# A message-passing layer on one core: sums of messages held feature-wise in SBUF, from one kind of matmul to another

## The diff under test

The sums are kept in SBUF as `aggT`, with features on the partitions and nodes along the free axis. In `sums`, the message tile (128 edges by 128 features, fp32) becomes the stationary side and a one-hot tile of 42 columns, fp32 too, moves; there are sixteen such matmuls for each block, and no split of the messages into parts. VectorE adds the block's 4 by 42 columns to `aggT` at the window's position (`add_sums`), and the DRAM array with its clearing, its accumulating transfers, its loads and the turns of its rows is gone. ScalarE clears `aggT` at the end of the preparation. The copy of the counts (`evac_adj`) moves from ScalarE to VectorE. TensorE does the sums between the second and third quarter of the second product. In the node stage the parts `Ta_hi` and `Ta_lo` are taken from `aggT`; the part of W3 is split by GpSimd, the last of four node products of the edge stage comes after the loop, and the turns of the counts are spread one to a row.

```diff
-            def clear_sums(r):
-                act.dma_start(agg_dram[r * P:(r + 1) * P, :], zeros).then_inc(zero_agg, 16)
+            def clear_sums(c0, c1):
+                half = (c1 - c0) // 2
+                a.copy(agg_flat[:, c0:c1].rearrange("p (q n) -> p q n", q=2),
+                       zeros[:, 0:half].rearrange("p (q n) -> p q n", q=1).to_broadcast([P, 2, half])).then_inc(agg_clear, 1)
...
+            act.wait_ge(m_out, 2 * R)
+            act.sem_inc(turn, 1)
+            clear_sums(R * D, KD * NW)
+            for r in range(R):
+                if r >= ZE:
+                    act.wait_ge(m_out, 2 * R + r - ZE + 1)
+                    act.sem_inc(turn, 1)
+                clear_sums(r * D, (r + 1) * D)
...
-                        wait(agg_summed, b.at(-1).count(16))
-                    wait(agg_evac, b.count(1))
-                    row = first_row(b)
-                    g.dma_start(agg_dram[bass.ds(row, W), :], agg_sb[0:W, b.slot, :], accum_op=ALU.add).then_inc(agg_summed, 16)
-
             def one_pass(p):
                 def step(s):
                     gather_q(s.at(2))
                     gather_p(s.at(3))
...
-            def message_high(b, half):
-
-                if b.real():
-                    c = half_of(half)
-                    if half == 0 and b.at(-1).real():
-                        dve_.wait_ge(agg_ready, b.at(-1).count(1))
-                    dve_.wait_ge(m2_ready, b.count(2, half + 1))
-                    v.tensor_copy(m_hi[:, c], m2[:, b.slot, c]).then_inc(mhi_ready, 1)
-
-            def message_low(b, half):
-
-                if b.real():
-                    c = half_of(half)
-                    dve_.wait_ge(mhi_ready, b.count(2, half + 1))
-                    v.tensor_tensor(m_lo[:, c], m2[:, b.slot, c], m_hi[:, c].bitcast(F32), ALU.subtract).then_inc(mlo_ready, 1)
 
...
-            def one_hots(b, e):
-
-                if b.real() and e < b.tiles():
-                    if e == 0 and b.at(-2).real():
+            def one_hots(b):
+
+                if b.real():
+                    if b.at(-2).real():
                         dve_.wait_ge(agg_ready, b.at(-2).count(1))
                         dve_.sem_inc(turn, 1)
                     i = bass.ds(b.number(), 1)
-                    v.tensor_scalar(oh_winr[:, b.slot, e, :], iota_src[:, 0:P], relT[:, e, i], None, ALU.is_equal).then_inc(
-                        oh_ready, 1 if e + 1 < b.tiles() else TE - e)
-
...
-            def window_sums(b):
+                    v.tensor_tensor(oh_dst[:, b.slot, :, :], iota_src[:, 0:W].rearrange("p (c w) -> p c w", c=1).to_broadcast([P, TE, W]),
+                                    relT[:, :, i].to_broadcast([P, TE, W]), ALU.is_equal).then_inc(oh_ready, 1)
+
+            def evac_adj(b):
                 if b.real():
                     if b.at(-2).real():
-                        dve_.wait_ge(agg_summed, b.at(-2).count(16))
+                        dve_.wait_ge(adj_summed, b.at(-2).count(16))
                     elif b.k == 0:
                         dve_.wait_ge(zero_out, 16 * (DROWS // P))
-                        dve_.wait_ge(zero_agg, 16 * (DROWS // P))
+                    dve_.wait_ge(adj_ready, b.count(1))
+                    v.tensor_copy(adj_sb[:, b.slot, :], ps_adj[:, 0:NC]).then_inc(adj_evac, 1)
+
+            def add_sums(b):
+
+                if b.real():
+                    if b.at(-1).real():
+                        dve_.wait_ge(agg_added, b.at(-1).count(1))
+                    elif b.k == 0:
+                        dve_.wait_ge(agg_clear, R + 1)
                     dve_.wait_ge(agg_ready, b.count(1))
-                    v.tensor_copy(agg_sb[:, b.slot, :], ps_agg[:, :]).then_inc(agg_evac, 1)
+                    dve_.sem_inc(turn, 1)
+                    row = v.value_load(base_i[0:1, bass.ds(b.number(), 1)], min_val=0, max_val=NP)
+                    v.tensor_tensor(aggT[:, :, bass.ds(row, W)], ps_agg[:, 0:KD * W].rearrange("p (k w) -> p k w", k=KD),
+                                    aggT[:, :, bass.ds(row, W)], ALU.add).then_inc(agg_added, 1)
 
             def step(s):
                 low(s, 0)
...
                 low(s, 1)
                 messages(s.at(-2), 0)
                 messages(s.at(-2), 1)
-                message_high(s.at(-2), 0)
-                message_high(s.at(-2), 1)
                 split_edge_attr(s.at(2))
                 count_one_hots(s.at(1), 0)
-                one_hots(s.at(-1), 0)
                 count_one_hots(s.at(1), 1)
-                one_hots(s.at(-1), 1)
                 x2_of(s, 0)
-                window_sums(s.at(-3))
+                one_hots(s.at(-1))
                 count_one_hots(s.at(1), 2)
-                one_hots(s.at(-1), 2)
                 count_one_hots(s.at(1), 3)
-                one_hots(s.at(-1), 3)
-                message_low(s.at(-2), 0)
                 x2_of(s, 1)
+                evac_adj(s)
                 h1_of(s.at(1), 0)
                 h1_of(s.at(1), 1)
                 x2_of(s, 2)
-                message_low(s.at(-2), 1)
+                add_sums(s.at(-2))
                 x2_of(s, 3)
+
...
             def sums(b):
                 if b.real():
-                    pe.wait_ge(oh_ready, b.count(TE))
-                    pe.wait_ge(mlo_ready, b.count(2))
+                    pe.wait_ge(oh_ready, b.count(1))
+                    pe.wait_ge(m2_ready, b.count(2))
                     if b.at(-1).real():
-                        pe.wait_ge(agg_evac, b.at(-1).count(1))
-                    for k in range(b.tiles()):
-                        for i, m in enumerate((m_hi, m_lo)):
-                            last = t.matmul(ps_agg[:, :], oh_winr[:, b.slot, k, :], m[:, cols(k)], start=(k == 0 and i == 0),
-                                            stop=(k == b.tiles() - 1 and i == 1))
+                        pe.wait_ge(agg_added, b.at(-1).count(1))
+                    for f in range(KD):
+                        for e in range(b.tiles()):
+                            last = t.matmul(ps_agg[:, f * W:(f + 1) * W], m2[:, b.slot, e * D + f * P:e * D + (f + 1) * P], oh_dst[:, b.slot, e, :],
+                                            start=(e == 0), stop=(e == b.tiles() - 1))
                     last.then_inc(agg_ready, 1)
...
                 adjacency(s)
                 second(s, 1)
+                sums(s.at(-2))
                 second(s, 2)
                 second(s, 3)
...
+            node_part(ZP, n * 32)
...
-                def load_rows(r):
-                    sp.dma_start(ag[:, cols(r)], agg_dram[r * P:(r + 1) * P, :]).then_inc(row_in[r], 16)
-
...
-                act.wait_ge(x2_evac, n * (NB * TE))
-                act.wait_ge(w3b_in, 16)
+                act.wait_ge(edges_done, 1)
+                act.wait_ge(agg_added, n * NB)
                 act.sem_inc(turn, 1)
-                for k in range(KD):
-                    split_high(wA_hi, raw[1], k, w3_hi)
...
+                for k in range(KD):
+                    g.tensor_copy(wA_hi[:, k, :], raw[1][:, k, :]).then_inc(w3_hi, 1)
                 wait(b4_in, 16)
                 for r in range(R):
                     g.tensor_tensor(X[:, cols(r)], X[:, cols(r)], b4[:, :], ALU.add).then_inc(xb_ready, 1)
...
+                    dve_.wait_ge(hi_ready, r + 1)
+                    v.tensor_tensor(by_chunk(Ta_lo, r), aggT[:, :, r * P:(r + 1) * P], by_chunk(Ta_hi, r).bitcast(F32), ALU.subtract).then_inc(lo_ready, 1)
 
...
-                def turn_rows(r):
-                    pe.wait_ge(row_in[r], 16)
-                    if r >= 2:
-                        pe.wait_ge(lo_ready, r - 1)
-                    turned(ps_Ta[r % 2], ag[:, cols(r)], T_ready)
 
                 def turn_u(r):
                     pe.wait_ge(us_ready, r + 1)
...
                         last = t.transpose(ps_adj[:, k * P:(k + 1) * P], adj_in[:, r % SLOTS, k * P:(k + 1) * P], ident[:, :])
                     last.then_inc(aT_ready, 1)
 
-                for r in range(AHEAD):
-                    turn_counts(r)
-                turn_rows(0)
+                turn_counts(0)
+                pe.wait_ge(w3_lo, KD)
+                pe.wait_ge(zx_ready, n * ZP)
+                pe.sem_inc(turn, 1)
                 for r in range(R):
-                    if r + 1 < R:
-                        turn_rows(r + 1)
-                    else:
+                    if r == R - 1:
                         turn_u(0)
-                    if r == 0:
-                        pe.wait_ge(w3_lo, KD)
                     if r >= 2:
                         pe.wait_ge(z_ready, r - 1)
                     pe.wait_ge(lo_ready, r + 1)
                     three_products(nc, ps_zm[r % 2], slot(Ta_hi, r), slot(Ta_lo, r), wA_hi, wA_lo, True, True).then_inc(z_out, 1)
```

More of the change, by code:

```diff
@@ L29 @@
 DROWS = NP + P
+ZP = 3
 W = 42
 NQ = 3
+NW = NP + W
 NC = 427
@@ L175, in gnn @@
         edge_sems, edge_numbers = [], top.enter_context(ExitStack())
```

(181 more changed lines are left out.)

120 lines of the change are left out of this document (48 added, 72 removed).

## The program it belongs to

```python
def mish(x):
    return x * jnp.tanh(jax.nn.softplus(x))
edge_feat = jnp.concatenate([x[src], x[dst], edge_attr], axis=-1)
h = mish(edge_feat @ W1 + b1)
messages = mish(h @ W2 + b2)
agg = jax.ops.segment_sum(messages, dst, num_segments=x.shape[0])
u = mish(jnp.concatenate([x, agg], axis=-1) @ W3 + b3)
out = u @ W4 + b4
y = x + out
```

## Baseline

| what | value |
|---|---|
| time, median of 3 runs (lowest, highest) | 1296.58 us (1296.42, 1302.98) |
| the profiled execution, its span | 1300.4 us |
| TensorE matmul busy | 1235.7 us (95%) |
| VectorE busy | 1018.8 us (78%) |
| ScalarE busy | 852.0 us (66%) |
| GpSimd busy | 668.0 us (51%) |
| bytes moved by DMA | 182.54 MB |

### Profiler output for the unedited kernel

One profiled execution on the slowest core, in us unless ns is written; L12 is line 12 of the kernel. 1 busy time (PEld: TensorE's weight loads), 2 busy tenths in 40 slices (PEclk: granted clock), 3 DMA queues, 4 the chain that ended last, 5 costly groups with the idle time before them and its releaser, 6 DMA issues. The chain is left out here.

```text
span 1300.4 us, 19267 instructions
## 1 busy us (share of the span) xinstructions
PE 1235.7 (95%) x6012; PEld 981.3 (75%) x6012; DVE 1018.8 (78%) x1799; ACT 852.0 (66%) x772; POOL 668.0 (51%) x482
## 2 busy tenths in 40 slices
PE   6997999999999999999999999988799987999998
PEld 5775777777777777777777777767587776888886
DVE  3426899999999999999999999876776258757444
ACT  2307999999999999999999999848432102312210
POOL 0057778787788778888888888244400000111000
PEclk8998999999999999999999999989899997999999
DMA  9998877877877788776777887796100620000001
GB/s 291 326 327 179 160 150 160 164 150 145 148 157 156 151 161 163 151 146 139 157 155 156 163 153 145 189 356 263 61 1 1 224 66 1 17 2 2 1 26 56
DMA packets 107195, 182.54 MB, mean 140 GB/s; under 512 B 34994, under 2 KB 44512, under 8 KB 106872
## 3 DMA queue, kind: packets, MB, share of 16 engines
q0 software_dynamic: 70704, 105.14, 42.2%
q1 hardware_dynamic: 29336, 64.35, 14.5%
q10 hardware_dynamic: 7088, 12.20, 2.9%
HBM read 140.68 MB, written 40.78 MB: 140 GB/s over the span
## 5 line engine op out<-in xcount | busy, mean ns | idle before, releaser
L230 POOL DMA_INDIRECT w_raw<-q_dram,idx_all x172 | 336.8, 1958 | 61.5 <-issue 48.0
L1082 PE MATMUL ps_x<-wA_hi,hT_hi 128*128 128x512 f32 x668 | 275.0, 412 | 1.3 <-DVE hT_lo L769 1.3
L1082 PE MATMUL ps_x<-wA_hi,hT_lo 128*128 128x512 f32 x668 | 263.8, 395 | 0.0
L1082 PE MATMUL ps_x<-wA_lo,hT_hi 128*128 128x512 f32 x668 | 263.7, 395 | 0.0
L230 POOL DMA_INDIRECT w_raw<-p_dram,idx_all x176 | 180.0, 1023 | 120.3 <-DMA q_dram<-x 61.8
L1082 PEld LDWEIGHTS ps_x<-wA_hi,hT_hi 128*128 128x128 f32 x668 | 125.3, 188 | 46.8 <-issue 16.4
L1082 PEld LDWEIGHTS ps_x<-wA_hi,hT_lo 128*128 128x128 f32 x668 | 125.2, 187 | 30.7
L1082 PEld LDWEIGHTS ps_x<-wA_lo,hT_hi 128*128 128x128 f32 x668 | 125.3, 188 | 26.6
L778 DVE TENSOR_TENSOR x<-ps_x,b 128x512 f32<-128x512 f32 x167 | 113.8, 682 | 26.1 <-PE ps_x L1082 26.1
L1770 POOL TENSOR_TENSOR tmp_n<-X,gam 128x512 f32<-128x512 f32 x10 | 13.9, 1394 | 228.4 <-DVE t_be L1855 183.6
L762 DVE TENSOR_TENSOR h<-ps_x,h 128x1024 f32<-128x1024 f32 x84 | 98.2, 1207 | 4.1 <-ACT h L948 4.1
(11 more groups left out here) (270 smaller groups left out, 2797.2 us busy)
## 6 DMA issues: line engine op xcount, KB each, us to landing
ea_raw<-in_eaT SPq DMA_DIRECT2D x88, 128.0 KB, 4.7
adj_dram<-adj_sb POOLq DMA_DIRECT2D x42, 210.2 KB, 9.6
adj_dram<-agg_sb ACTq DMA_DIRECT2D x11, 640.5 KB, 13.2
U_lo<-adj_dram SPq DMA_DIRECT2D x10, 640.0 KB, 9.5
adjT_dram<-adjT_sb SPq DMA_DIRECT2D x10, 640.0 KB, 9.8
adjT_rest<-adjT_dram SPq DMA_DIRECT2D x7, 640.0 KB, 9.6
w_raw_g<-in_w SPq DMA_DIRECT2D x4, 1024.0 KB, 7.8
agg_dram<-agg_sb POOLq DMA_DIRECT2D x42, 84.0 KB, 3.7
```

The source lines that it names most:

```text
L230: g.indirect_dma_start(G[:, slot, c * D:(c + 1) * D], None, rows, bass.IndirectOffsetOnAxis(ap=idx_all[:, i:i + 1], axis=0), **op).then_in ...
L1082: last = t.matmul(ps_x2[c % 2][:, :], h[:, b.slot, e], w[:, k, :], start=(k == 0 and i == 0), stop=(k == KD - 1 and i == 2))
```

## Expected

The prediction took TensorE to bound the edge stage. Its terms were 1297 + 70 (new sums) - 15 (shorter end, row turns and DRAM clearing gone) = 1352 us, stated as 1350, range 1290 to 1372.

## Timing with the edit

New time over old: 1.0851, so slower.

The changed kernel takes 1408.19 us (median of 4 runs, 1403.38 to 1414.72) against 1297.34 us before (now with a fourth run); the ratio is 1.0851 with a 95% interval from 1.081 to 1.0891. It is slower by 8.5%, and slower than the whole range that was given.

The account below looks back on a forecast made before the run.

Parts of the forecast that it names:

- What bounds the kernel: Edge stage: TensorE, busy 677.7 of 680 us, sets its length; relief of VectorE, GpSimd and ScalarE returns nothing.
- The price of the new sums: Edge stage, per block: 32 load and product pairs at 112 ns, 3.6 us, 1.74 us more than before.
- The clock: Edge stage, 145 to 825 us: granted clock 1.00 read from the old profile, no term for a change.
- the 70 forecast: Edge stage: 1.74 us more a block for the sums, paid by about 40 of 42 blocks, +70 us.
- The gain at the end: End of edge stage: last sum to first node product 15.2 to about 5 us, -10; ten turns gone, -4 us.

## Looking back

### Why the prediction was wrong

The prediction said 1350 us with a range up to 1372, and 1408.19 us were measured: the right direction and too small a loss. Step by step:

- **What bounds the kernel: right.** It said that the edge stage lasts as long as TensorE's own work and that relief of VectorE, GpSimd and ScalarE returns nothing. TensorE is busy for 679.81 of 680 us, and VectorE, with 144 us less work, waits 211.5 us for it before one line. (VectorE lost 3.4 us a block, 144 us over 42, where 4.4 were estimated; it did not enter the sum.)
- **The price of the new sums: right in size, in part by luck in its working.** It said that an fp32 product is two pairs of load and product, that each pair costs an estimated 112 ns because the weight load of an ordinary 4-byte operand sets the pace, so 3.6 us a block instead of 1.86, +1.74 us. Measured: 32 pairs in 3.66 us, 16 in 1.88, so (3.66 - 1.88) / 16 = 0.111 us a pair, and blocks of 19.06 us where they took 17.35. That the moving columns are not what is paid was shown by moving 128 columns instead of 42, which left a block at 19.06 us; that the number of pairs is, by holding the operands as fp32r, which halved the pairs, took 1.86 us and left a block at 17.30 us. That the load is the part of a pair that counts remains an inference, as no run changed it alone. The prediction got its 112 ns by adding the difference of two load durations (about 50 ns) to the 64 ns of narrow turns. Durations do not add up like that in general: turns with 128 moving columns, whose loads last 142 ns, follow each other every 109 ns (the prediction read 115 from 16 in 1.91 us), and the sum products with 128 moving columns, whose loads last 192 ns, every 112. The Trainium skill, in "TensorE: Matmul & The Clock Gate", section "LDWEIGHTS (loading the stationary operand)", puts a load at its columns / 1.2 in ns whatever its rows, which gives an estimated 107 ns for 128 columns. The trace's 111 ns a pair is near that; the twelve turns of 42 rows ahead of the edge stage, whose loads have 128 columns too, follow each other every 64 ns, so for them the measurement decides against it.
- **The clock: the step that failed.** The sum of the prediction took the granted clock of the stage, 1.00 in the profile of before, over to the new kernel without a term. It was 0.95: after the sums of 26 blocks the clock fell from 1.00 (2.4 GHz) to 0.50 (1.2 GHz) for the next few microseconds, where 512-column products follow by 0.43 us instead of 0.23, and such a block took 20.6 us instead of 19.06. 26 x 1.56 = 41 us. Up to the end of the last sums the kernel lost 117 us where 70 were forecast; these 41 are most of the 47 missed, and two more falls after the sums of the last blocks are in the rest. TensorE never stood idle ahead of these falls; what it did before each was a block's 32 pairs of a load and a product of 42 moving columns, 3.66 us at full clock (16 of the 26 falls came within the last half microsecond of them). Two kernels keep all the products and lose the falls: with the sums in two stretches of 1.9 us and 512-column products between them the kernel took 1372.4 us, and with 128 columns moving in one stretch of 3.73 us it took 1370.2, both at clock 1.00 in the edge loop, against 1408.2. Up to the end of the last sums these two lost 74.4 and 73.8 us against the kernel before, close to the 70 forecast: without the falls the sum of the prediction holds up to there.
- **The gain at the end: right where it was looked for, too large in the sum.** It said 15.2 us from last sum to first node product would become 5, and ten turns of 0.4 us would go: -14 us, and -1 us at the start. From the start of the last sum to the first node product it is now 6.5 us (962.5 to 968.96), though one product of the nodes has moved in between; but the node stage behind gave half of that back, and -4.1 us are left. From the first node product to the first use of the stage's result it takes 53.2 us, where it took 48.6. The turns of rows went as forecast, but two of the ten groups of count turns, 2.4 us, moved from the gap ahead of the first node product to behind it; the node products took 1.6 us more, with 16 of 132 at half clock instead of 8; and TensorE's waits grew from 3.0 to 6.6 us. The longest, 3.34 us, ended with a low part for which VectorE in turn had waited 4.90 us for ScalarE's high part. At the start nothing was gained: the first of the second products starts at 114.4 us before and 114.5 after. The low parts are now taken from SBUF at a mean of 995 ns, where they took 688 ns from PSUM. SBUF alone does not make them slow: five of the ten took 676 to 693 ns, and the five of 956 to 1770 ns each ran beside an arithmetic instruction of GpSimd; taken from PSUM they took no longer beside GpSimd. What this cost TensorE no run isolates.

The main cause of the measured outcome is the number of weight load and product pairs on the engine that bounds the stage: sixteen fp32 products of 42 columns are 32 pairs and take 3.66 us a block, where eight wide products took 1.86. With the pairs halved by fp32r operands (which leaves the low part of the messages out) and the rest of the change kept, the kernel took 0.9976 of the time before instead of 1.0851. Of the 8.5%, about 3% (1.0851 against 1.0547 and 1.0567) is the clock that these narrow products cost their neighbours, and some 5.7% the sixteen further pairs (1.0547 against 0.9976), less the 0.2% that the rest gains.

The Trainium skill says in the same page, in Part 1, section "What's actually happening", that the throttled state is the default and that activity releases it. The trace agrees at the end of the edge stage of the kernel before: from 845.6 to 860.4 us TensorE was busy for 9.72 of 14.80 us, and the clock had a mean of 0.78. In the loop of the changed kernel busy time did not keep the clock up: by the busy rows TensorE had instructions under way for 3.60 of 3.60 us ahead of the fall, and the clock fell all the same.

### What to carry to other kernels

Price a matmul by its pair of load and product and not by its moving columns alone: here a pair with a 128-column 4-byte load costs 111 ns whether 42 or 128 columns move, so a 42-column product wastes most of it, and fp32 pays it twice. Read the granted clock of the stage in the new kernel as a term of its own: a stretch of loads with few moving columns ran at full speed, and the wide products behind it paid 1.56 us a time; moving more columns, or putting wide products in between, took that back at no cost in time. Taking 144 us of work off an engine that waits for another one is worth, together with the shorter end, what the experiment with halved pairs shows: 0.2%.

### What the runs showed of the hardware

- The clock fell without any idle time of TensorE: 3.60 of 3.60 us busy at 1.00, then 0.50. A wider moving tile, 128 instead of 42 columns in nearly the same time (3.73 against 3.66 us), kept it at 1.00 through the whole loop, and made the kernel 38 us faster for three times the columns.
- Whether a block's sums are followed by a fall goes in runs: three to seven blocks in a row with one, then three without, though the work of each is the same. Of the changed kernel's four runs the fastest (1403.38 us) had the highest mean clock, 0.952, and the slowest (1414.72) the lowest, 0.946. That the falls make its spread is not shown: the kernel before, without falls in its loop, spread from 1296.80 to 1305.39 us in 13 runs.
- Loads of fp32 and of fp32r have the same duration (median 192 ns at full clock in both kernels) and the same pace, 16 in 1.86 us and 32 in 3.66 us. Twelve turns ahead of the edge stage with 42 moving columns as well, but loads of 42 rows, took 64 ns a pair.
- A subtraction of 128x512 with both inputs in SBUF took VectorE 676 to 693 ns in five of ten cases, and 956 to 1770 ns in the five where GpSimd ran arithmetic on SBUF at the same time. With one input in PSUM, in the kernel before, it took 675 to 693 ns in either case. The ten of the changed kernel, then the ten of the kernel before:

```profile
L1355 DVE TENSOR_TENSOR n_Ta_lo<-aggT,n_Ta_hi 128x512 fp32r<-128x512 f32 x10 | 9.9, 995 | 7.3 <-ACT n_Ta_hi L1216 7.0
```

```profile
L1397 DVE TENSOR_TENSOR n_Ta_lo<-n_ps_Ta,n_Ta_hi 128x512 fp32r<-128x512 f32 x10 | 6.9, 688 | 13.9 <-ACT n_Ta_hi L1266 13.8
```
